# Depthwise convolution with gates and a 1x1 mix: wider unit pitch, and the stores on another queue

**Trace summary.** The page is one execution under the profiler, slowest core; times in us unless marked ns, Lnnn a source line. Parts: engine busy times, 40 slices in busy tenths (PEclk is TensorE's granted clock), DMA queues, the critical chain, the costliest instruction groups (busy, mean ns, idle before and its releaser), DMA issues.

```text
span 2965.2 us, 104418 instructions
## 1 busy us (share of the span) xinstructions
PE 2908.7 (98%) x45200; PEld 2065.8 (70%) x45200; DVE 2357.1 (79%) x4184; ACT 1388.4 (47%) x3107; POOL 1416.3 (48%) x1040
## 2 busy tenths in 40 slices
PE   8999999999999999999999999999999999999986
PEld 6877777777777777777777767777777777777731
DVE  6678788788888888888887888878888888888876
ACT  4654544544544445445445445444454454454410
POOL 5654544545545445445454454454454454554510
PEclk9999999999999999999999999999999999999975
DMA  4379999999999999999999999999999999999989
GB/s 144 134 224 285 279 284 284 280 281 280 286 281 281 286 277 285 278 282 287 277 283 284 281 284 282 284 278 283 277 287 282 279 287 278 283 287 277 284 238 304
DMA packets 122101, 809.13 MB, mean 273 GB/s; under 512 B 21574, under 2 KB 23622, under 8 KB 23622
## 3 DMA queue, kind: packets, MB, share of 16 engines
q1 hardware_dynamic: 121414, 808.03, 91.2%
q10 hardware_dynamic: 576, 0.02, 0.0%
HBM read 538.22 MB, written 269.75 MB: 272 GB/s over the span
## 4 chain that ended last, share of the span: by engine, by line
PE 95%; DMA 4%; SPq 0%; DVE 0%; ACT 0%; issue 0%; DVEq 0%; ACTq 0%
PE ps_conv L593 77%; PE ps_mix L611 15%; PE ps_mix L593 2%; DMA out_dram<-xres 1%; DMA out_dram<-xin 1%; DMA xin<-in_x_dram 1%; SPq L235 0%; DMA xres<-in_x_dram 0%; DVE xres L453 0%; PE ps_mix L629 0%; DMA box_scratch<-Y 0%; SPq L242 0%; PE ps_mix L634 0%; PE ps_mix L625 0%; DVE Y L398 0%; DMA Y<-in_L_conv_w_dram 0%
## 5 line engine op out<-in xcount | busy, mean ns | idle before, releaser
L308 POOL TENSOR_TENSOR lo<-xT,hi 128x1088 fp32r<-128x1088 f32 (+1 forms) x512 | 1149.7, 2272 | 503.3 <-PE ps_conv L593 487.4
L333 ACT ACTIVATE hi<-xT 128x1088 fp32r<-128x1088 f32 (+1 forms) x512 | 543.2, 1092 | 1234.0 <-DVE xT L435 1230.8
L593 PE MATMUL ps_conv<-hi,whi 32*128 32x512 f32 x11904 | 817.5, 417 | 4.2 <-ACT hi L333 3.2
L593 PEld LDWEIGHTS ps_conv<-hi,whi 32*128 32x128 f32 x11904 | 591.2, 186 | 303.1 <-ACT Y L350 193.6
L593 PE MATMUL ps_conv<-hi,wlo 32*128 32x512 f32 x11904 | 796.8, 408 | 0.0
L593 PE MATMUL ps_conv<-lo,whi 32*128 32x512 f32 x11904 | 791.9, 408 | 0.0
L453 DVE SCALAR_TENSOR_TENSOR xres<-ps_mix,ob,xres 128x1024 f32<-128x1024 f32 x496 | 614.0, 1280 | 119.7 <-PE ps_mix L611 105.2
L593 PEld LDWEIGHTS ps_conv<-lo,whi 32*128 32x128 f32 x11904 | 624.1, 186 | 122.0
L593 PEld LDWEIGHTS ps_conv<-hi,wlo 32*128 32x128 f32 x11904 | 614.8, 186 | 125.5
L316 POOL TENSOR_TENSOR wlo<-boxes,whi 128x160 fp32r<-128x160 f32 x512 | 260.1, 529 | 917.5 <-PE ps_conv L593 819.1
L508 DVE TENSOR_SCALAR Y<-ps_conv,cbias 128x512 f32<-128x512 f32 x496 | 349.8, 747 | 401.0 <-PE ps_conv L593 401.0
(11 more groups left out here) (68 smaller groups left out, 335.7 us busy)
## 6 DMA issues: line engine op xcount, KB each, us to landing
xin<-in_x_dram SPq DMA_DIRECT2D x256, 1024.0 KB, 5.2
xres<-in_x_dram SPq DMA_DIRECT2D x496, 512.0 KB, 7.4
out_dram<-xres SPq DMA_DIRECT2D x496, 512.0 KB, 5.8
xin<-in_x_dram SPq DMA_DIRECT2D x16, 512.0 KB, 9.9
out_dram<-xin SPq DMA_DIRECT2D x16, 512.0 KB, 10.7
boxes<-box_scratch SPq DMA_DIRECT2D x16, 80.0 KB, 1.9
box_scratch<-Y SPq DMA_DIRECT2D x1, 1120.0 KB
box_scratch<-Y SPq DMA_DIRECT2D x1, 160.0 KB
```

Source lines behind the costliest of these rows:

```text
L308: nc.gpsimd.tensor_tensor(lo[:, G * a:G * z, 0:KW], xT[:, G * a:G * z], hi[:, G * a:G * z, 0:KW].bitcast(f32), ALU.subtract).then_inc(lo_d ...
L333: nc.scalar.activation(hi[:, G * a:G * z, 0:KW], xT[:, G * a:G * z], ACT.Copy).then_inc(hi_done, 1)
L593: last = mm(bank(c, par, mix), taps(w, c, par, r, s), windows(src, c, r, s), start=(k == 0), stop=(k == LAST))
```

**Timings so far.**

| what | before |
|---|---|
| time, median of 3 runs | 2962.42 us (2960.24 to 2965.75) |
| the profiled execution's own time | 2967.02 us |
| its span | 2965.2 us |
| TensorE matmul, busy | 2908.7 us (98%) |
| TensorE weight load, busy | 2065.8 us (70%) |
| VectorE, busy | 2357.1 us (79%) |
| ScalarE, busy | 1388.4 us (47%) |
| GpSimd, busy | 1416.3 us (48%) |
| moved by DMA | 809.13 MB, mean 273 GB/s |
| chain that ended last | TensorE 95%, DMA 4% |

**Task.**

```python
# x: (16, 64, 256, 256) float32
xm = dwconv(x, w7, pad 3) + dwconv(x, w5, pad 2) + dwconv(x, w3, pad 1)   # with biases
y = mean(xm, axis=(2, 3))
y = relu(y @ fc1_w.T + fc1_b)
y = sigmoid(y @ fc2_w.T + fc2_b)
out = einsum('nchw,oc->nohw', xm * y[:, :, None, None], w1x1) + b1x1 + x
```

**Change tried.** One unit (two groups of 33 float32) of `hi` and `lo` takes 68 elements, 272 bytes, in place of 66, 264 bytes. The windows that TensorE reads, and the writes of ScalarE and GpSimd, follow that. The stores of the results are issued by ScalarE, between its copies of `whi` and of `hi` in a step, and in the tail after the gates; SyncE's program keeps the loads.

```diff
--- before.py
+++ after.py
@@ -41,6 +41,7 @@
     EDGE = RW * 8
     G = 2
     SL = KW + 1
+    UP = 2 * SL + 2
     SUB = 20 * CW
     TAB = 3 * SUB
     PLACE = (1, 2, 0)
@@ -67,8 +68,8 @@
         xin = sb("xin", [P, 2, RW, W])
         edges = sb("edges", [P, 2, RW, 8])
         xT = sb("xT", [P, U * G, KW])
-        hi = sb("hi", [P, U * G, SL], f32r)
-        lo = sb("lo", [P, U * G, SL], f32r)
+        hi = sb("hi", [P, U, UP], f32r)
+        lo = sb("lo", [P, U, UP], f32r)
         boxes = sb("boxes", [P, NQ, BOX])
         whi = sb("whi", [P, 2, TAB], f32r)
         wlo = sb("wlo", [P, TAB], f32r)
@@ -181,6 +182,10 @@
 
         RES = [xres[:, 0], xres[:, 1]] + [xin[:, p].rearrange("p r w -> p (r w)") for p in range(2)]
 
+        def runs(tile, a, z):
+
+            return tile[:, a:z, 0:G * SL].rearrange("p u (g k) -> p u g k", g=G)[:, :, :, 0:KW]
+
         def res_use(u):
 
             v = u - (NT - NQ)
@@ -234,13 +239,6 @@
                 for s in range(2):
                     sp.dma_start(RES[b][C * s:C * s + C], x_stripes[u // NQ, 2 * (u % NQ) + s]
                                  ).then_inc(res_loaded[b], 16)
-
-            def store_out(u):
-                b, uses = res_use(u)
-                sp.wait_ge(out_done, 2 * u + 2)
-                for s in range(2):
-                    sp.dma_start(out_stripes[u // NQ, 2 * (u % NQ) + s], RES[b][C * s:C * s + C]
-                                 ).then_inc(out_stored[b], 16)
 
             load_x(0)
 
@@ -262,8 +260,6 @@
                 u = t - NQ
                 if u >= 0:
                     load_res(u)
-                if u >= 1:
-                    store_out(u - 1)
                 if t + 3 < NT:
                     if t + 3 < NQ:
                         sp.wait_ge(wlo_done, 2 * t + 4)
@@ -274,14 +270,11 @@
 
             first = NT - NQ
             load_res(first)
-            store_out(first - 1)
             load_res(first + 1)
             sp.wait_ge(tin_done, 6 * NT)
             load_res(first + 2)
-            for u in range(first, NT):
-                store_out(u)
-                if u + 3 < NT:
-                    load_res(u + 3)
+            for u in range(first + 3, NT):
+                load_res(u)
             for b in range(4):
                 sp.wait_ge(out_stored[b], 32 * (NT // 2 - 4 if b < 2 else 4))
 
@@ -305,8 +298,8 @@
                 need(pool, conv_done, 4 * t)
                 for h, (a, z) in enumerate(PARTS):
                     pool.wait_ge(hi_done, 2 * t + h + 1)
-                    nc.gpsimd.tensor_tensor(lo[:, G * a:G * z, 0:KW], xT[:, G * a:G * z],
-                                            hi[:, G * a:G * z, 0:KW].bitcast(f32), ALU.subtract
+                    nc.gpsimd.tensor_tensor(runs(lo, a, z), xT[:, G * a:G * z].rearrange("p (u g) k -> p u g k", g=G),
+                                            runs(hi, a, z).bitcast(f32), ALU.subtract
                                             ).then_inc(lo_done, 1)
 
             def w_lo(t):
@@ -330,8 +323,8 @@
                 need(act, hi_used, t)
                 for h, (a, z) in enumerate(PARTS):
                     act.wait_ge(tin_done, 6 * t + 2 * h + 4)
-                    nc.scalar.activation(hi[:, G * a:G * z, 0:KW], xT[:, G * a:G * z], ACT.Copy
-                                         ).then_inc(hi_done, 1)
+                    nc.scalar.activation(runs(hi, a, z), xT[:, G * a:G * z].rearrange("p (u g) k -> p u g k", g=G),
+                                         ACT.Copy).then_inc(hi_done, 1)
 
             def w_hi(t):
                 if t < NQ:
@@ -356,6 +349,13 @@
                     act.wait_ge(vec_evac, 2 * t + c - 1)
                     nc.scalar.activation(kept(ch, n % 2), kept(ch, n % 2), ACT.Copy, accum_out=sums[:, ch:ch + 1]
                                          ).then_inc(sum_done, 1)
+
+            def store_out(u):
+                b, uses = res_use(u)
+                act.wait_ge(out_done, 2 * u + 2)
+                for s in range(2):
+                    act.dma_start(out_stripes[u // NQ, 2 * (u % NQ) + s], RES[b][C * s:C * s + C]
+                                  ).then_inc(out_stored[b], 16)
 
             def gates(n):
                 act.wait_ge(se_fc2, 2 * n)
@@ -383,9 +383,15 @@
                     gates(t // NQ)
                 if t + 1 < NT:
                     w_hi(t + 1)
+                if t > NQ:
+                    store_out(t - NQ - 1)
+                if t + 1 < NT:
                     x_hi(t + 1)
                 evacuate(t)
+            store_out(NT - NQ - 1)
             gates(N)
+            for u in range(NT - NQ, NT):
+                store_out(u)
 
         @block_.vector
         def _(dve):
@@ -564,7 +570,7 @@
             units = [(r, s) for r in (0, 1, -1, 2) for s in range(3)]
             slots = [(w, src, r, s) for w, src in ((whi, hi), (wlo, hi), (whi, lo)) for r, s in units]
             LAST = 35
-            PER = U * G * SL
+            PER = U * UP
 
             def taps(w, c, par, r, s):
                 a = PLACE[s] * SUB + (8 - 4 * r) * CW
@@ -572,8 +578,8 @@
                 return tab[:, a:a + P]
 
             def windows(src, c, r, s):
-                first = 2 * s * SL + (KW, 0, SL, 1)[r + 1]
-                return bass.AP(src, 32 * c * PER + first, [[PER, 32], [4 * SL, JW], [1, KW]])
+                first = s * UP + (KW, 0, SL, 1)[r + 1]
+                return bass.AP(src, 32 * c * PER + first, [[PER, 32], [2 * UP, JW], [1, KW]])
 
             def conv_slots(t, par, mix, a, b):
                 for k in range(a, b):
```

**Estimate beforehand.** The prediction took TensorE to bound the kernel, with DMA the limit in the tail. From 2962.4 us it added 6 for late evacuations and took off 7 for the tail: about 2961 us, range 2947 to 2975.

**Outcome.** Change in run time: -1.5%.

The kernel got faster: 2919.78 us (median of 4 runs, 2918.34 to 2922.47) against 2964.09 us for the kernel before, run beside it; the ratio is 0.9852 with a 95% interval of 0.9835 to 0.9869. The prediction was 2961 us in a range of 2947 to 2975, so it missed, and on the quick side.

The account below looks back on a forecast made before the run.

Parts of the forecast that it names:

- I expect nothing from the pitch: TensorE's reads of the 128-byte runs, and the writes: the wider pitch changes only their start bytes, gain nothing.
- The evacuation comes 0.45 us late in the first step of each image, 6 us more: Store issues hold ScalarE 1.13 us against 0.68 us of room; TensorE's next convolution waits, 6 us more over 14 images.
- The tail is 7 us shorter: After the last convolution, loads and stores no longer wait behind each other: 2 us of DMA idle time and perhaps more, 7 us less.
- TensorE bounds the kernel: Whole kernel: the chain of waits is 95% TensorE, a step being 9.17 us of convolution and 1.90 us of mix.
- usual steps have room on ScalarE for the stores: In a usual step ScalarE waits over 5 us for the transposes where the stores go, so they are free.
- DMA at 0.95 of the time: Steady steps: DMA share of 0.95 leaves little room but makes no wait on TensorE.

**Why the prediction was wrong.**

The kernel took 2919.8 us where 2961 were forecast. The forecast gave nothing to the wider pitch; it charged 6 us for evacuations that come late in the first step of each image, since ScalarE now issues stores there, and took 7 us off the tail after the last convolution. (It counted 14 such steps and the kernel has 15, a matter of 0.5 us.)

**The main cause.** The 272 bytes put more of TensorE's windows on a 16-byte start, and those are read faster. A window is a series of 128-byte runs. At 264 bytes per unit, the windows that begin one unit further on start 8 bytes off a multiple of 16; the slots of four matmuls that read them took 264.6 and 261.7 ns, and at 272 bytes 231.4 and 230.0 ns. There are six such slots in the 36 of a convolution, which save some 195 ns; the other slots give about 24 ns back. The convolution fell from 9.18 to 9.01 us, and 0.17 us over 240 steps is 41 us. With the pitch alone, the stores left on SyncE's queue, the kernel took 2921.5 us against 2962.6, ratio 0.9857; with the stores moved alone it took 2959.6, ratio 0.9988; with both 2919.8 against 2964.1, ratio 0.9852.

That it is the start and not the width was shown by two runs that left the pitch and moved the data. At 272 bytes with everything 4 bytes further on, no window starts at a multiple of 16, all kinds of slots took 256 to 263 ns, and the kernel took 3049.9 us. At the old 264 bytes with everything 8 bytes further on, the slow and the quick windows changed places (239 and 240 ns for the windows that begin one unit further on, 261 to 266 for the aligned ones of before), and the kernel took 3008.9 us. A pitch of 280 bytes, again 8 off, took 2981.8 us, and 288 bytes, a multiple of 16, 2923.1. A multiple of 32 is not needed: at 272 bytes the windows one unit further on start 16 bytes off a multiple of 32 and are among the quickest.

The Trainium skill, SBUF — State Buffer, section Specifications (TRN2), gives the memory lines of 16 bytes and says that each crossing to a new line has a price. By it a run of 128 bytes touches 8 lines where it starts on one and 9 elsewhere, an estimate of 12.5% more lines. At 272 bytes the trace has 229 to 231 ns for the aligned windows that begin one or two units further on and 259 to 260 ns for such windows 4 bytes off, 13%, which agrees. The windows of the first unit have 236 to 240 and 252 ns, 6%, and at 288 bytes the averages are 241 and 249 ns, 3%: these agree in sign only. So the 16 bytes are shown as what decides between quick and slow, and the price of a crossing is not.

**"I expect nothing from the pitch".** This is the step that failed: the term was put at nothing and was worth 41 us. It rested on the durations of 48 matmuls of the kernel before, 391 to 421 ns, read as one class. That minimum, median and maximum cannot tell one class from two: with all data moved by 4 bytes, so that no window was aligned, the same row read 417 to 423, so most of the 30 ns of spread was the effect itself. The durations also blur it, since matmuls overlap; the starts do not, and slot by slot they had shown 236 to 238 against 262 to 265 ns in the kernel before. As the convolution is 83% of a step (9.18 of 11.08 us), and the rest of it stayed as it was, 32 ns in six slots were worth more than all that the other terms moved. The same comparison between offsets 0 and 4 (windows 4 bytes off a multiple of 16) would have found 238 against 251 ns.

**"The evacuation comes 0.45 us late in the first step of each image, 6 us more".** It did not. The forecast charged ScalarE with the 1.13 us that two issues hold the queue. Timeline of ScalarE in such a step of the kernel after (start us, us, engine, line, what, [idle before]; ACTq is its queue):

```profile
1405.70 0.26 ACT L363 ACTIVATE gate<-ps_mix,fc2bd 128x1 f32<-128x1 f32 x1 [5.86 <-PE ps_mix L640]
1405.71 0.47 ACTq L357 DMA_DIRECT2D out_dram<-xres  x1
1405.86 0.25 ACT L363 ACTIVATE gate<-ps_mix,fc2bd 128x1 f32<-128x1 f32 x1
1406.00 0.34 ACT L334 ACTIVATE whi<-boxes 128x160 fp32r<-128x160 f32 x1
1406.22 0.61 ACTq L357 DMA_DIRECT2D out_dram<-xres  x1
1406.23 0.34 ACT L334 ACTIVATE whi<-boxes 128x160 fp32r<-128x160 f32 x1
1406.94 2.14 ACT L326 ACTIVATE hi<-xT 128x1088 fp32r<-128x1088 f32 x2 [0.37 <-DVE xT L441]
1409.33 0.75 ACT L343 ACTIVATE Y<-ps_conv,cbias 128x512 f32<-128x512 f32 x1 [0.25 <-PE ps_conv L599]
```

The issues lie beside the activations, not after them: the first ran during the gate's activations, the second began with the last `whi` copy and ended before the `hi` copies, which waited for VectorE anyway (0.37 us, and 0.33 before). The first step of an image is longer than a usual one by 1.355 us after and by 1.35 before, and with the stores moved alone both steps have the length of before (12.435 and 11.08 us). The term was zero.

**"The tail is 7 us shorter".** In the two profiles it looks so: from the last convolution's mix to the end 120.9 us (2844.27 to 2965.2) and 115.0 (2805.59 to 2920.6). But with the pitch alone, and SyncE issuing everything in the old order, it took 115.5 us (2803.32 to 2918.8), and with the stores alone 113.6. The profiled run of the kernel before was itself 4.6 us above its median of 2962.42. The median times give the stores 3 us alone (ratio 0.9988, interval 0.9979 to 0.9998), and 1.8 us between the kernels with the new pitch, which is within their scatter. Tail windows, 50 us each, of the kernel with the pitch alone:

```profile
2831.00:2881.00 50.00, 35.24 (x260) 9.17 (x252) 38.35 (x48) 0.00 (x0) 0.00 (x0) 0.70 1.01 335
```

and of the kernel after:

```profile
2831.00:2881.00 50.00, 36.98 (x252) 10.09 (x248) 37.37 (x47) 0.00 (x0) 0.00 (x0) 0.57 1.01 335
```

With one queue or two, the DMA engines are busy throughout (1.01) and move 335 GB/s. The kernel before had moved 308 there in its one trace, on one queue as well, so the second queue does not explain that difference. The direction was right, and the size about half, 3 us with an interval from 0.6 to 6. The Trainium skill, DMA: Bandwidth & Descriptors, section Issuing engines are not separate DMA queues, says that issuing from several engines saves only the sequencers' time, as the same DMA engines do the work; these two windows agree.

**What was right.** TensorE bounds the kernel, usual steps have room on ScalarE for the stores, and DMA at 0.95 of the time still set no step's length as a rule. It did twice: in the kernel after VectorE waited 2.94 us for a load of `xres` at 366 us and 1.47 us for another at 2127 us, and the three late steps there cost 2.4 us together. In the profiles with the pitch alone and with the stores alone there was no such late step.

**What stays open.** The pitch of 280 bytes has as many aligned windows as 264 and took 22 us longer with the same queues (2981.8 and 2959.6). Also, the two multiples of 16 spread the same sum otherwise over their slots. So something beside the start within 16 bytes has a part of up to 12 ns per slot, and no run shows what. A new pitch also changes the size of `hi` and `lo`, and so perhaps where the tiles behind them lie, the tables of taps among them; no run moved these alone. The move by 4 bytes left the sizes as they were, so the main effect does not hang on it. Whether ScalarE's and GpSimd's writes play a part was not separated; they took the same time but for the shift by 4 bytes (1134 ns for the larger `hi` copy after, 1122 before).

**What to carry to other kernels.**

When TensorE is the bound, look at where its moving operand's contiguous runs start in each partition: short runs (here 128 bytes) at a multiple of 16 bytes took 229 to 243 ns per slot of four matmuls, others 248 to 266, and a few bytes of padding per unit were worth 1.4% of the kernel. Before ruling such an effect out, compare starts of like matmuls grouped by offset; a minimum, median and maximum over all of them hides two classes. And count only the engine's own gap when stores move to a computing engine's queue: the issue may lie beside its instructions.

**What the runs showed of the hardware.**

- Slots of four concurrent 32-row matmuls with 512 columns of 128-byte runs: 229 to 243 ns where all runs start at a multiple of 16 bytes, 248 to 266 ns elsewhere, at a granted clock of 1.00. In the kernel before, a start 8 bytes off a multiple cost more (262 to 265 ns) than one 4 bytes before or behind it (248 to 256); at 280 bytes these overlap (256 to 259 and 252 to 261).
- The effect does not depend on the DMA traffic: 265.6 ns at a DMA share of 0.58 and 264.6 ns at 0.95 for the same slot.
- GpSimd's subtraction into `lo` got quicker when the data lay 4 bytes further on: 2123 ns in place of 2339 for 128x1088. It was not on the path, and no run shows why.
- Two store issues of 0.47 and 0.61 us on ScalarE's queue ran at the same time as its activations.
